# A block-inverse stage of its own, dissolved into the pipelined first stage

### What does this kernel compute?

```python
q, k, v = (silu(causal_conv(x @ W)) for W in (Wq, Wk, Wv))
beta = sigmoid(x @ Wb)                                  # 4 heads
q, k = l2norm(q), l2norm(k)                             # x / sqrt(sum(x*x) + 1e-12)
kb = k * beta
A = where(tri_lo_strict, kb @ k.T, 0.0)                 # 32x32 for each chunk and head
inv = solve_triangular(eye + A, eye, lower=True, unit_diagonal=True)
u, w = inv @ (v * beta), inv @ kb
```

### What was edited?

Stage i is deleted. Stage a gets its parts, with 256 tokens in place of 128: `beta` from the transposed xb that it already holds, `squares` from q and k in SBUF, `powers` with the scaling of the keys, `kT`, `gram`, `keep`, `gather`, and four pieces `inverse0` to `inverse3` in each step, two columns each. One set of 128 matrices belongs to a sequence; its inverse spreads over the four steps of a later sequence. The sigmoid is now made of powers on GpSimd, 1 / (1 + e^-z), with ScalarE copying -z. The mask is negated so that the inverse adds where it subtracted. The list of shares is new, and the period stays 10.437 (the old sum divided by the old depth). Five buffers go from two to one (`phik_rows`, `phiq_own`, `v_own`, `resid`, `xa`), with waits for their readers.

```diff
-    DEPTH = 4.779
+    PERIOD = 10.437
-              ("lnB_stats", 1.69), ("lnB", 1.72), ("xbT", 3.97), ("qkv1", 3.91), ("conv", 1.64), ("qkvT", 0.01)]
+              ("lnB_stats", 2.29), ("lnB", 4.0), ("xbT", 1.39), ("qkv1", 0.11), ("beta", 4.14), ("conv", 1.31),
+              ("qkvT", 1.43), ("squares", 2.59), ("powers", 1.48), ("kT", 0.02), ("gram", 1.54), ("keep", 2.06),
+              ("gather", 33.88), ("inverse0", 2.71), ("inverse1", 2.74), ("inverse2", 2.76), ("inverse3", 0.01)]
-    order = pipelined(shares, STEPS, DEPTH)
+    order = pipelined(shares, STEPS, sum(share for _, share in shares) / PERIOD)
...
+            def powers(i, s):
+                pool.wait_ge(S["ssq_ready"], seq(i, s))
+                in_sbuf(pool, i, s, "beta")
+                if not_first(i, s, 2):
+                    pool.wait_ge(coef_stored[s % 2], 16 * uses(i, s, 2))
+                beta = base[s][:, :, 2]
+                link(pool.tensor_tensor(beta, e_base[:], beta, ALU.pow))
+                link(pool.tensor_tensor(beta, beta, one_base[:], ALU.add))
+                link(pool.tensor_tensor(coef[s][:], base[s][:], powers_half[:], ALU.pow))
+                pool.tensor_tensor(coef[s][:, :, 1], coef[s][:, :, 1], coef[s][:, :, 2], ALU.mult)\
+                    .then_inc(S["coef_ready"], 1)
+                pool.wait_ge(S["coef_ready"], seq(i, s))
...
+                pool.tensor_tensor(kn[s][:].rearrange("p t (h d) -> p t h d", h=HEADS),
+                                   qkv_rows[s][:, 1].rearrange("p t (h d) -> p t h d", h=HEADS),
+                                   coef[s][:, :, 1, :, None].broadcast_to([P, T, HEADS, HEAD]), ALU.mult)\
+                    .then_inc(S["kn_ready"], 1)
...
+            def invert(piece):
+                def stage(i, s):
+                    m = s * PIECES + piece
+                    A_, T_ = A_sets[i % 2], T_sets[i % 2]
+                    if m == 0:
+                        dve.wait_ge(sets_in[i % 2], 32 * (i // 2 + 1))
+                        link(dve.memset(T_[:].rearrange("p a b -> p (a b)")[:, 0::CUT + 1], 1.0))
+                        return
+                    for j in columns_of[m]:
+                        below_j = slice(j + 1, CUT)
+                        shape = [P, j, CUT - 1 - j]
+                        part = product[:, 0:shape[1] * shape[2]].rearrange("p (c r) -> p c r", c=j)
+                        link(dve.tensor_tensor(part, A_[:, j:j + 1, below_j].broadcast_to(shape),
+                                               T_[:, 0:j, j:j + 1].broadcast_to(shape), ALU.mult))
+                        rest = T_[:, 0:j, below_j]
+                        ins = dve.tensor_tensor(rest, rest, part, ALU.add)
+                        if j < CUT - 2:
+                            link(ins)
...
+            def beta(i, s):
+                dst = open_bank(i, s, "beta", "xbT")
+                for t in range(T):
+                    for c in range(C):
+                        ins = pe.matmul(dst[:, t * HEADS:(t + 1) * HEADS], xbT[s][:, c, tile_cols(t)], Wb_sb[:, c],
+                                        start=(c == 0), stop=(c == C - 1))
+                fill(ins, s, "beta")
+
+            def turn_keys(i, s):
+                dst = open_bank(i, s, "kT")
+                pe.wait_ge(S["kn_ready"], seq(i, s))
+                for r in range(PAIRS):
+                    for t in range(T):
+                        ins = pe.transpose(dst[:, r * TOK + t * P:r * TOK + (t + 1) * P],
+                                           kn[s][:, t, r * P:(r + 1) * P], ident[:])
+                fill(ins, s, "kT")
...
-        phase_i(nc, w, k, scratch, batches, banks)
```

More of the change, by code:

```diff
@@ L30 @@
 BANKS = 8
+CUT = 32
 def pipelined(shares, steps, depth):
@@ L295, in phase_a @@
         "xdT": ["xdT"], "ffn": ["ffn"], "xbT": ["xbT"], "qkv1": ["raw0", "raw1", "raw2"],
-        "qkvT": ["qkvT0", "qkvT1", "qkvT2"],
+        "beta": ["beta"], "qkvT": ["qkvT0", "qkvT1", "qkvT2"], "kT": ["kT"], "gram": ["G0", "G1"],
     }
     plan = PsumPlan(order, jobs_of, banks.count, batches)
+    HEADS, HEAD = 4, D // 4
+    PAIRS = HEADS // 2
+    BLOCKS = P // CUT
+    SIDE = CUT * CUT
+    PIECES = 4
+    columns_of = [[0]] + [[2 * m - 1, 2 * m] for m in range(1, STEPS * PIECES)]
     x_v = x.rearrange("(n t p) d -> n p t d", t=T, p=P)
+    coef_v = scratch["coef"].rearrange("(n t p) c -> n p t c", t=T, p=P)
+    below_v = scratch["below"].rearrange("n (h p j) -> n p h j", h=HEADS, j=CUT)
+    sets_v = {n: scratch[n].rearrange("(i n) (q m) -> i (n q) m", n=STEPS * T, m=SIDE) for n in ("below", "inverse")}
     out_v = {n: scratch[n].rearrange("(n t p) d -> n p t d", t=T, p=P) for n in ("xb", "q", "k", "v")}
@@ L328, in phase_a @@
         b1_col = sb("b1", [P, M])
+        Wb_sb = sb("Wb", [P, C, HEADS])
         b2_row = sb("b2", [P, D])
@@ L370, in phase_a @@
         shift = slots("shift", [P, 4, T], 4)
+        base = slots("base", [P, T, 3, HEADS], 2)
+        coef = slots("coef", [P, T, 3, HEADS], 2)
+        powers_half = sb("powers_half", [P, T, 3, HEADS])
+        e_base = sb("e_base", [P, T, HEADS])
+        one_base = sb("one_base", [P, T, HEADS])
+        kn = slots("kn", [P, T, D], 1)
+        kT = slots("kT", [P, PAIRS, TOK], 1)
+        below = slots("below", [P, T, HEADS, CUT], 2)
+        drop_block = sb("drop_block", [P, CUT])
+        A_sets = [sb(f"A{n}", [P, CUT, CUT]) for n in range(2)]
+        T_sets = [sb(f"T{n}", [P, CUT, CUT]) for n in range(2)]
+        product = sb("product", [P, SIDE // 4])
         rden = slots("rden", [P, T, H], 2)
@@ L384, in phase_a @@
         loads += [(cols[n][:], w[n].rearrange("(c p) -> p c", p=P)) for n in cols]
+        loads += [(Wb_sb[:], w["Wb"].rearrange("(c p) n -> p c n", p=P))]
         loads += [(taps[:, n], w["conv_" + t].rearrange("(c p) k -> p c k", p=P)) for n, t in enumerate("qkv")]
@@ L405, in _ @@
                 pool.memset(eps5[:], 1e-5)
-                pool.memset(v_own[0][:], 0.0)
-                pool.memset(v_own[1][:], 0.0).then_inc(made, 1)
+                pool.memset(powers_half[:], -0.5)
+                pool.memset(e_base[:], math.e)
+                pool.memset(one_base[:], 1.0)
+                pool.memset(v_own[0][:], 0.0).then_inc(made, 1)
                 pool.wait_ge(made, 1)
@@ L429, in _ @@
             def _(dve):
+                for b in range(BLOCKS):
+                    rows = slice(b * CUT, (b + 1) * CUT)
+                    dve.tensor_tensor(drop_block[rows], k["ident"][rows, rows], k["keep_causal"][rows, rows], ALU.subtract)
                 dve.wait_ge(landed, 16 * len(loads))
@@ L451, in phase_a @@
                  "lnA_rstd", "xa_ready", "xd_ready", "resid2_ready", "lnB_var", "lnB_rstd",
-                 "xb_ready", "cv_ready", "dve_chain", "pool_chain"]
+                 "xb_ready", "cv_ready", "squares_ready", "ssq_ready", "coef_ready", "kn_ready", "below_ready",
+                 "inverse_ready", "dve_chain", "pool_chain"]
         S = {n: sem(n) for n in names}
-        x_in, xb_stored, qkv_stored = ([sem(f"{n}{m}") for m in range(count)] for n, count in (
-            ("x_in", XS), ("xb_stored", OUTS), ("qkv_stored", OUTS)))
+        x_in, xb_stored, qkv_stored, coef_stored, below_stored, sets_in, inverse_stored = (
+            [sem(f"{n}{m}") for m in range(count)] for n, count in (
+                ("x_in", XS), ("xb_stored", OUTS), ("qkv_stored", OUTS), ("coef_stored", 2), ("below_stored", 2),
+                ("sets_in", 2), ("inverse_stored", 2)))
         def uses(i, s, n):
@@ L513, in store_qkv, with store_coef, store_below, gather @@
                     sp.dma_start(out_v[name][i * STEPS + s], qkv_rows[s][:, n]).then_inc(qkv_stored[s % OUTS], 16)
-            run(sp, order, batches, {"load": load, "lnB": store_xb, "qkvT": store_qkv})
+            def store_coef(i, s):
+                alone(sp, S["coef_ready"], seq(i, s))
+                sp.dma_start(coef_v[i * STEPS + s], coef[s][:].rearrange("p t n h -> p t (n h)"))\
+                  .then_inc(coef_stored[s % 2], 16)
+            def store_below(i, s):
+                alone(sp, S["below_ready"], seq(i, s))
+                for t in range(T):
+                    sp.dma_start(below_v[(i * STEPS + s) * T + t], below[s][:, t]).then_inc(below_stored[s % 2], 16)
+            def gather(i, s):
+                if s < STEPS - 1:
+                    return
+                if i >= 2:
+                    alone(sp, inverse_stored[i % 2], 16 * (i // 2))
+                for m in range(2):
+                    alone(sp, below_stored[m], 16 * T * (STEPS // 2) * (i + 1))
+                for sets in (A_sets, T_sets):
+                    sp.dma_start(sets[i % 2][:].rearrange("p a b -> p (a b)"), sets_v["below"][i])\
+                      .then_inc(sets_in[i % 2], 16)
+            def store_inverse(i, s):
+                if s == STEPS - 1:
+                    alone(sp, S["inverse_ready"], i + 1)
```

(109 more changed lines are left out.)

273 lines of the change are left out of this document (15 added, 258 removed).

### What does the profiler show before the change?

One profiled execution on the slowest core, in us unless ns is written; L12 is line 12 of the kernel. 1 busy time (PEld: TensorE's weight loads), 2 busy tenths in 40 slices (PEclk: granted clock), 3 DMA queues, 4 the chain that ended last, 5 costly groups with the idle time before them and its releaser, 6 DMA issues. The chain is left out here.

```text
span 5957.4 us, 119901 instructions
## 1 busy us (share of the span) xinstructions
PE 5355.5 (90%) x42776; PEld 4244.1 (71%) x42776; DVE 4264.6 (72%) x13841; ACT 2668.3 (45%) x6214; POOL 2612.1 (44%) x3780
## 2 busy tenths in 40 slices
PE   6999999999999999988966636999999999999987
PEld 5888888888888888867944424777777777777755
DVE  4777777777777777762238875888888888888871
ACT  2555555555555555542133322444444444444441
POOL 1222222222222222222277742666666666666660
PEclk8999999999999999998955556999999999999998
DMA  1011011011011011006755542222222222222211
GB/s 41 28 36 37 29 35 36 29 34 37 29 35 36 29 35 36 29 29 134 190 149 141 141 108 57 61 62 62 62 61 62 61 60 59 60 62 61 62 35 45
DMA packets 599702, 357.50 MB, mean 60 GB/s; under 512 B 336400, under 2 KB 589136, under 8 KB 599120
## 3 DMA queue, kind: packets, MB, share of 16 engines
q1 hardware_dynamic: 528656, 314.18, 18.9%
q10 hardware_dynamic: 65664, 16.78, 1.2%
q0 software_dynamic: 4800, 18.88, 1.1%
HBM read 212.59 MB, written 137.10 MB: 59 GB/s over the span
## 5 line engine op out<-in xcount | busy, mean ns | idle before, releaser
L526 POOL TENSOR_TENSOR a_shift<-a_mean_var,a_eps 128x2 f32<-128x2 f32 x256 | 71.3, 279 | 1834.9 <-DVE a_mean_var L736 1834.9
L2136 PE MATMUL c_bank<-c_xT,c_gate 128*128 128x512 f32 x1024 | 503.0, 614 | 0.7 <-ACT c_statsT L1889 0.7
L750 DVE SCALAR_TENSOR_TENSOR a_cv<-a_raw,a_taps,a_cv 128x256 f32<-128x256 f32 x1152 | 461.9, 479 | 19.5 <-ACT a_cv L628 10.0
L820 PE MATMUL a_bank<-a_w,a_hidden 128*128 128x256 f32 x2048 | 459.1, 382 | 0.9 <-ACT a_hidden L613 0.9
L918 PE MATMUL a_bank<-a_turned,a_w 128*128 128x256 f32 x2048 | 453.0, 379 | 1.1 <-ACT a_turned L574 1.1
L820 PEld LDWEIGHTS a_bank<-a_w,a_hidden 128*128 128x128 f32 x2048 | 383.8, 190 | 71.8 <-issue 20.6
L918 PEld LDWEIGHTS a_bank<-a_turned,a_w 128*128 128x128 f32 x2048 | 384.1, 190 | 51.2 <-ACT a_turned L574 1.6
L1786 POOL TENSOR_TENSOR c_expd<-c_e,c_logit 128x16 f32<-128x16 f32 x128 | 371.7, 2904 | 50.7 <-DVE c_logit L1972 37.9
L1772 POOL TENSOR_TENSOR c_stats<-c_l2sq,half 128x16 f32<-128x16 f32 x128 | 373.4, 2917 | 15.1 <-DVE c_l2sq L1961 15.1
L2140 PEld LDWEIGHTS c_bank<-c_statsT,c_gate_stats 128*128 128x128 f32 x2048 | 270.0, 192 | 124.9 <-issue 124.9
L1356 POOL TENSOR_TENSOR i_coef<-i_base,i_exponent 128x12 f32<-128x12 f32 x128 | 298.9, 2335 | 71.6 <-issue 52.8
(11 more groups left out here) (295 smaller groups left out, 14140.7 us busy)
## 6 DMA issues: line engine op xcount, KB each, us to landing
a_x<-in_x SPq DMA_DIRECT2D x64, 256.0 KB, 3.3
scratch_xb<-a_xb SPq DMA_DIRECT2D x64, 256.0 KB, 2.1
scratch_q<-a_qkv_rows SPq DMA_DIRECT2D x64, 256.0 KB, 2.2
scratch_k<-a_qkv_rows SPq DMA_DIRECT2D x64, 256.0 KB, 2.7
scratch_v<-a_qkv_rows SPq DMA_DIRECT2D x64, 256.0 KB, 3.0
b_window<-scratch_v SPq DMA_DIRECT2D x8, 2048.0 KB, 22.1
scratch_long<-b_out ACTq DMA_DIRECT2D x8, 2048.0 KB, 24.4
scratch_short<-b_out POOLq DMA_DIRECT2D x8, 2048.0 KB, 18.0
```

The lines of the kernel that those rows point to most:

```text
L750: ins = dve.scalar_tensor_tensor(cv[s][:, n, c], raw[s][:, n, c, j:j + TOK], taps[:, n, c, j:j + 1], cv[s][:, n, c], ALU.mult, ALU.add)
L820: ins = pe.matmul(dst[:, t * D:(t + 1) * D], src[s][:, c, tile_cols(t)], weight[:, c], start=(c == 0), stop=(c == chunks - 1))
L2136: pe.matmul(dst[:].rearrange("p (h t) -> p h t", h=H), gate1[:, c, cols], xT[sl][:, c:c + 1].broadcast_to([P, H, P]), start=(c == 0), stop ...
```

### How long did it take before?

| | |
|---|---|
| median of 3 runs | 5963.18 us (5955.74 to 5968.25) |
| profiled execution, its span | 5957.4 us |
| TensorE (PE) busy in the span | 5355.5 us, 90% |
| VectorE (DVE) busy | 4264.6 us, 72% |
| ScalarE (ACT) busy | 2668.3 us, 45% |
| GpSimd (POOL) busy | 2612.1 us, 44% |
| powers of stage i (`i_coef`, 128x12, L1356), first and last start | 3013.0 and 3514.3 us |
| one such operation on GpSimd, mean | 2335 ns |
| one reduction of stage i (`i_base<-i_squares`, L1398) on VectorE, mean | 686 ns |

### What did the forecast say?

The prediction took TensorE to bound the first stage, with the inverse stage wholly on the path: 5963 - 590 + 173 + 50 = 5596 us, plus a little for single-buffer waits, gave 5605 us, range 5530 to 5700.

### Faster or slower?

The kernel now needs 4.6% less time.

The new kernel takes 5687.12 us (median of 4 runs, 5685.98 to 5687.42) against 5964.44 us for the kernel before. The ratio is 0.9535, with a 95% interval of 0.9522 to 0.9549. The forecast was 5605 us in a range of 5530 to 5700.

A forecast was written before the change was run, and what follows sets the result against it.

The forecast's parts named there:

- The stage's price: Inverse stage, from about 2985 to about 3610 us, all on the path at half clock: deleting it takes 590 us off.
- The drain: End of the first stage: the last sequence's powers, gather and 31 inverse columns run with nothing beside them, about 50 us.
- TensorE's new work: First stage, per step: products with Wb 1.0 us, four transposes 0.63 us, grams about 0.5 us; 2.2 us in all.
- VectorE's: First stage, per step: inverse 5.1 us, sums and masks about 2.2 us; 38.3 us in all, 39 to 40 as one chain.
- The step: First stage: a step put at 43.9 us, 2.7 us more, or 173 us over 64 steps.
- the term for the waits: First stage: two nearly full engines handing work over in fixed order wait more; step put at 43.9 us against TensorE's 42.1.
- The base: First stage before the change: 64 steps of 256 tokens in 2600 us, so about 41.2 us a step.
- a little more: Allowance for waits on single buffers, on top of the sum of 5596 us; predicted time 5605 us.
- a step of 51 us: Slower case: VectorE's chain and single buffers stretch each first-stage step by over 9 us, giving 6010 us; chance of slower 0.02.

The follow-up runs named there:

- run 603: The kernel before with stage i left out, inverses filled with zeros and coefficients with ones by DMA: 5379.55 us, ratio 0.9023; the deletion is worth 603 us.

### Why was the prediction right, and where a term was off?

**The main cause.** The kernel became faster because a whole stage with its barrier left the path. With that stage alone left out, and nothing moved anywhere, the kernel before fell from 5959.5 to 5357 us (5379.6 us measured, less 22.9 us by which filler stores delayed its start), so by 603 us. Stage a and its drain took 330 us of that back: 5687 us. The outcome is the difference of these two: 272 us less than the 5959.5 us measured beside the test kernels, 277 us less than the 5964.4 us measured beside the new kernel.

**The stage's price was right.** The forecast took 590 us off, by the time at which stage c's first transposes could start. The trace has 601 us, the run 603 us. It also said that stage c would still need about 30 us to start; it is 40.1 us from stage b's last product to stage c's first.

**The drain was right.** The forecast put 50 us for the last sequence's powers, gather and inverse with nothing beside them. From the last transposes of xb to stage b's first product it went from 44.6 to 95.4 us, by 50.8 us. With the inverse's columns left out 21.9 us of it go.

**TensorE's new work was right, VectorE's in part by luck.** TensorE's was forecast at 2.2 us a step and is 2.3 us by its rows. VectorE was forecast at 38.3 us of work, and at 39 to 40 us because the inverse is now one dependent chain; it is at 871.84 / 22.29 = 39.1 us, from 31.0 us. The inverse takes 120.6 / 22.29 = 5.4 us (forecast 5.1) and the sums and masks 1.9 us (forecast 2.2), which makes 38.3 us as forecast. But the rest is hardly the chain: VectorE stood idle only 8.4 us in the 1000 us ahead of the inverse's operations, 0.4 us a step, and idle time is not in the 39.1 us. Most of it is the convolution, which runs beside GpSimd's adds now and went from 7.3 to 8.8 us a step in this stretch. So the sum came out for a reason that the forecast did not name.

**The step was mis-sized.** The forecast let a step grow by 2.7 us, or 173 us in all: 2.2 us of work for TensorE, and 0.5 us because "two nearly full engines that hand work to each other in a fixed order will wait more". It is 4.50 us, over 63 intervals 283.5 us, and that is the whole distance between the forecast of 5605 us and 5687 us, and more. So the term for the waits, 0.5 us, was too small: beside 2.3 us of new work the step grew by 2.2 us. The base was read as 41.2 us, as stretch divided by steps; start to start it is 40.37 us. Per step TensorE's busy time grew from 39.4 to 42.3 us, which is 0.6 us more than its new work, and its idle time from 0.95 to 2.5 us. The direction was right, and two things are behind the size:

1. VectorE. The inverse gives it 15 dependent operations a step, and TensorE waits for what stands behind them: in 1000 us 14.0 us for the scaled queries, from which its next products (den) sum the denominators, and 21.8 us, in 3.6 us pieces once a sequence, for the bank that VectorE empties into the queries' features (phiq). With the inverse's columns left out the first wait was gone, the second 11.3 us, a step was 42.51 us, 2.36 us less, and the kernel took 5516.6 us.
2. The clock. After a wait for ScalarE's copy of the turned keys (0.75 us) and one for VectorE (1.45 us), close together, TensorE was granted 0.80 of full speed from 1550 to 1555 us and 0.51 from 1555 to 1560 us. That is the lower of its two levels, 1.2 GHz of 2.4, for about 7 us (an estimate from these two shares). The products with ffnT took 3.62 us instead of 1.89 us. The forecast counted waits, and not what they do to the work behind them. With useless products in these gaps, 0.9 us a step, and the same results, a step was 1.17 us shorter and the kernel took 5614.8 us against 5687.1 us. This agrees with the Trainium skill, "TensorE: Matmul & The Clock Gate", Part 1, which says that the low clock is the resting state and that activity lifts it.

The two overlap, since VectorE's lateness makes part of the gaps; their savings must not be added.

**Rivals.** The five buffers cut to one each, for which the forecast allowed "a little more", and the new order of the parts were not tried by themselves. With the inverse's columns left out both remain, as does the slower convolution (567 ns an operation, 479 ns in the kernel before), and the step is then only 2.14 us above the kernel before, about TensorE's new work; so by themselves they add little.

The hop over ScalarE, 0.75 us each step, is not itself the loss: with the gram (the products of the keys with each other) moved behind den and the transposes of phik, the wait for ScalarE vanished, the wait for VectorE grew from 14.0 to 30.4 us in 1000 us, and the kernel took 5696.9 us.

**A test that said something else than was hoped.** With TensorE's new work cut to a remainder the kernel took 5716.1 us, more than with it; with the inverse out as well 5547.9 us, again more than with the inverse out alone (5516.6 us). In both the gap ahead of the gram grew from 0.75 to 1.74 us and the mean of an ffnT product rose, from 475 to 573 ns and from 380 to 494 ns. Cutting work from an engine that waits made the kernel slower, and what this work costs at a steady clock stays open.

**A slip in the forecast.** It said that a step of 51 us would give 6010 us. By its own terms, 9.8 us more in 64 steps, that is 6050 us. Nothing else rests on it.

### What carries over to other kernels?

A short stage behind a barrier, at half clock, is worth nearly its whole wall time when its work fits under another stage: here 603 us went and 330 us came back. When two engines go to about nine tenths each (here 94% and 87% of stage a), price the gaps as well as the work, and look up in the timeline what clock TensorE has after each gap: two short waits close together, here 0.75 and 1.45 us, cost more than their length. And a test kernel that leaves out part of TensorE's work where TensorE waits doesn't measure that work, as the gaps grow and the clock goes with them; fill the gap, or compare at equal clock.

### What did the runs show of the hardware that was not expected?

**Useful by being busy.** About 0.9 us of products a step whose results nobody reads made the kernel 72 us faster.

**GpSimd holds up VectorE.** The timeline of the new kernel, where a GpSimd add over 512 columns meets VectorE operations with two operands in SBUF:

```profile
1516.28 1.27 POOL L604 TENSOR_TENSOR a_x<-a_x 128x512 f32<-128x512 f32 x1
...
1516.76 2.49 DVE L877 SCALAR_TENSOR_TENSOR a_cv<-a_raw,a_taps,a_cv 128x256 f32<-128x256 f32 x2 [0.16 <-DVE a_scaled L809]
1517.63 1.33 POOL L605 TENSOR_TENSOR a_x<-a_x,a_b 128x512 f32<-128x512 f32 x1
```

```profile
1534.29 1.28 POOL L613 TENSOR_TENSOR a_resid<-a_xa,a_ffn_bias 128x512 f32<-128x512 f32 x1 [1.21 <-ACT a_xa L658]
1534.55 1.28 DVE L924 TENSOR_TENSOR a_product<-a_A,a_T 128x240 f32<-128x240 f32 x1
...
1536.31 0.41 DVE L924 TENSOR_TENSOR a_product<-a_A,a_T 128x240 f32<-128x240 f32 x1
```

The same product takes 1.28 us beside the add and 0.41 us alone. The new order puts these adds beside the convolution, whose mean went from 479 to 566 ns; its busy time went from 7.2 to 8.9 us a step (461.9 and 566.8 us in 64 steps), which the forecast's 38.3 us of work for VectorE did not hold. The Trainium skill, "SBUF — State Buffer", section "SBUF: two separate sides", says that VectorE and GpSimd share a pair of ports under an exclusive lock held for a whole instruction, and that a VectorE operation with two SBUF inputs contends for it with a GpSimd operation that reads SBUF. The adds agree. The powers do not: beside the one of 4.29 us (`a_coef`, L625) VectorE's operations of the quantiser, which read two SBUF operands, took their usual 0.75 us for two. What these stalls cost the kernel wasn't tried; they were still there with the inverse's columns left out, when TensorE's wait for the scaled queries was gone.
